# First attention of a two-layer token model: output projection with stationary weights, and work moved between engines

**Trace summary.** How to read it: one execution, slowest core, us unless ns; L and a number is a source line. 1 busy time by engine, 2 the same in 40 slices (tenths; PEclk the granted TensorE clock), 3 DMA queues, 4 the chain that set the end, 5 groups by cost and what they waited for, 6 DMA issues and landing times. The chain is left out here.

```text
span 1996.1 us, 38027 instructions
## 1 busy us (share of the span) xinstructions
PE 1667.5 (84%) x11680; PEld 1232.9 (62%) x11681; DVE 790.9 (40%) x2107; ACT 852.5 (43%) x3258; POOL 676.6 (34%) x766
## 2 busy tenths in 40 slices
PE   7589999999957877788409999999936888769999
PEld 6346666666645665566309999999914454446666
DVE  6645555555533665565320000000045666531111
ACT  1146666666636756665104444444322333211110
POOL 3445555555523455555411111111035243300000
PEclk9689999999987988878559999999967888779999
DMA  5322222222200011010235454455381010000000
GB/s 178 138 63 56 64 62 62 63 56 62 67 29 13 26 32 66 24 66 17 74 126 187 176 182 177 181 185 185 114 213 32 24 47 28 12 16 8 16 16 24
DMA packets 81783, 158.11 MB, mean 79 GB/s; under 512 B 27264, under 2 KB 64448, under 8 KB 73232
## 3 DMA queue, kind: packets, MB, share of 16 engines
q1 hardware_dynamic: 69600, 137.38, 21.8%
q0 software_dynamic: 7760, 13.54, 2.1%
q10 hardware_dynamic: 4352, 6.29, 0.9%
HBM read 101.42 MB, written 17.98 MB: 60 GB/s over the span
## 5 line engine op out<-in xcount | busy, mean ns | idle before, releaser
L1558 PE MATMUL bank<-arena 128*128 128x128 f32 x1760 | 207.8, 277 | 0.0
L1558 PEld LDWEIGHTS bank<-arena 128*128 128x128 f32 x1760 | 203.3, 194 | 0.1
L1570 PE MATMUL bank<-arena 128*128 x880 | 198.9, 379 | 0.0
L1344 ACT ACTIVATE arena<-bank,arena 96x96 f32<-96x96 f32 x512 | 163.8, 346 | 61.7 <-DVE arena L1102 61.2
L709 POOL TENSOR_TENSOR arena<-arena 128x384 f32<-128x384 f32 x128 | 126.9, 998 | 183.9 <-PE bank L541 143.9
L419 ACT ACTIVATE arena<-bank,arena 96x96 f32<-96x96 f32 x512 | 164.5, 336 | 52.1 <-DVE arena L410 50.3
L1641 DVE TENSOR_TENSOR arena<-bank,arena 128x256 f32<-128x256 f32 x55 | 23.4, 425 | 392.8 <-PE bank L1570 392.8
L1570 PEld LDWEIGHTS bank<-arena 128*128 128x128 f32 x880 | 163.2, 190 | 19.8
L1526 POOL DMA_INDIRECT arena<-norm_rows,arena x55 | 52.4, 953 | 356.2 <-DMA arena<-token_list 356.2
L1675 ACT ACTIVATE arena<-bank,arena 128x128 f32<-128x128 f32 x440 | 125.4, 368 | 92.6 <-PE bank L1558 92.6
L1282 POOL TENSOR_TENSOR arena<-arena 96x384 f32<-96x384 f32 x128 | 104.5, 826 | 123.0 <-DVE arena L1106 122.7
(11 more groups left out here) (221 smaller groups left out, 3071.1 us busy)
## 6 DMA issues: line engine op xcount, KB each, us to landing
arena<-in_W1b SPq DMA_DIRECT2D x55, 1028.0 KB, 4.7
arena<-arena SPq DMA_DIRECT2D x512, 48.0 KB, 2.0
arena<-in_W SPq DMA_DIRECT2D x8, 1024.0 KB, 5.8
expert_rows<-arena SPq DMA_DIRECT2D x55, 128.0 KB, 1.7
arena<-in_patches SPq DMA_DIRECT2D x8, 768.0 KB, 4.4
arena<-arena ACTq DMA_DIRECT2D x16, 384.0 KB, 2.9
arena<-arena SPq DMA_DIRECT2D x16, 384.0 KB, 2.9
norm_rows<-arena SPq DMA_DIRECT2D x8, 384.0 KB
```

Source lines behind the costliest of these rows:

```text
L1344: last = nc.scalar.activation(prob2[:, s, b, :], rs.bank(n)[0:T, b * T:(b + 1) * T], ACT.Exp, bias=mx2[:, s, b:b + 1], accum_out=sm2[:, s, ...
L1558: last = nc.tensor.matmul(r1.bank(m)[:, j * P:(j + 1) * P], W1s[:, s % AHEAD, at:at + P], xT[:, s % 2, k, :], start=(k == 0), stop=(k == K ...
L1570: last = nc.tensor.matmul(r2.bank(s)[:, 0:D], midT[:, s % 2, k, :], W2[:, bass.ds(e, 1), k, :], start=(k == 0), stop=(k == KH - 1))
```

**Old kernel.**

| | us |
|---|---|
| median of 3 runs | 1995.3 |
| lowest, highest | 1994.94, 2003.35 |
| the profiled execution, its own time | 1997.92 |
| its span in the profile | 1996.1 |

**Reference program.**

```python
h = h + _L0_attn_ref(_layernorm(h), ...)
h = h + _L0_ffn_ref(_layernorm(h), ...)

def _L0_attn_ref(x, ...):            # b, s, d = 32, 96, 256; H, DH = 16, 64; all float32
    residual = x
    h = (x - mu) * jax.lax.rsqrt(var + LN_EPS) * ln_scale + ln_bias
    c_q = h @ w_down_q.T             # 256 -> 128
    c_kv = h @ w_down_kv.T
    q = (c_q @ w_up_q.T).reshape(b, s, H, DH).transpose(0, 2, 1, 3)
    k = (c_kv @ w_up_k.T).reshape(b, s, H, DH).transpose(0, 2, 1, 3)
    v = (c_kv @ w_up_v.T).reshape(b, s, H, DH).transpose(0, 2, 1, 3)
    q = _apply_rope_subspace(q, DR)
    k = _apply_rope_subspace(k, DR)
    scores = jnp.einsum('bhqd,bhkd->bhqk', q, k) * scale
    attn = jax.nn.softmax(scores, axis=-1)
    out = jnp.einsum('bhqk,bhkd->bhqd', attn, v)
    out = out.transpose(0, 2, 1, 3).reshape(b, s, H * DH)
    return out @ w_out.T + residual
```

**Patch.** The output projection of a chunk keeps `woT` stationary (2 products of 384 columns) where it kept the attention output stationary (4 products of 256 columns). Its result has the model columns on the partitions, so ScalarE copies the sums to `sumT` in step 2, and TensorE turns them back at the end of step 3 (`turn_sums`, eight transposes a group) into two places of the ring, from which VectorE adds them to `h`. The V tile goes ahead of the values in all steps but 1 and 5. The transposed normalised rows are scaled by VectorE straight into `hnT`, at the end of step 7, where ScalarE scaled them into `lnT` in step 6 and a DMA took them to `hnT`. The rows for `zz` and `xres` are made in two parts, in steps 6 and 7, and the statistics are taken in step 4. GpSimd takes the chain of the reciprocal deviations in step 5, behind the normalisation of the probabilities; it was in step 4 and ahead of it.

```diff
--- before.py
+++ after.py
@@ -283,6 +283,7 @@
         swapped = work1.take([P, 2, 2, GT])
         rot = work1.take([P, 2, 2, GT])
         oT = work1.take([P, 2, GT])
+        sumT = work1.take([P, KD, GT])
         w1_loaded = sem("w1_loaded")
 
         work = Space(arena, scratch1, ARENA)
@@ -458,12 +459,14 @@
         swap_in = [[sem(f"swap_in_{x}{s}") for s in range(2)] for x in "qk"]
         LT, LAV = 3, 5
         LEAD = 3
-        DOWN_STEP, LN_OUT_STEP = 4, 6
-        DOWN_M, LN_M, PER_GROUP = 15, 23, 28
+
+        V_LATE = (1, 5)
+        TURN_STEP, DOWN_STEP, LN_OUT_STEP = 3, 4, 7
+        TURN_M, DOWN_M, LN_M, PER_GROUP = 12, 17, 28, 30
         N_START = 12
         ra = ring(0, 2, N_START, groups=1)
         rp = ring(0, 2, PER_GROUP)
-        rf = ring(0, 2, 2, groups=1)
+        rf = ring(0, 2, 4, groups=1)
         rs = ring(2, 2, NH)
         rt = ring(4, 1, NH)
         rv = ring(5, 1, NCH)
@@ -474,7 +477,7 @@
 
         def step_m(c):
 
-            return 3 * c + (2 if c > DOWN_STEP else 0) + (2 if c > LN_OUT_STEP else 0)
+            return 3 * c + (2 if c > TURN_STEP else 0) + (2 if c > DOWN_STEP else 0)
 
         def chunk_of(g, k):
 
@@ -559,14 +562,28 @@
                 def output(g, c):
 
                     pe.wait_ge(o_cols, NCH * g + c + 1)
-                    for b in range(GB):
-                        if c == 0 and b % 2 == 0:
-                            acc.wait_free(pe, g, b // 2)
-                        last = nc.tensor.matmul(acc.bank(b // 2)[0:T, b % 2 * D:(b % 2 + 1) * D],
-                                                oT[:, c % 2, b * T:(b + 1) * T], w["woT"][:, c, :],
-                                                start=(c == 0 and b % 2 == 0), stop=(c == NCH - 1 and b % 2 == 1))
-                        if c == NCH - 1 and b % 2 == 1:
-                            acc.fill(last, b // 2)
+                    for j in range(KD):
+                        if c == 0:
+                            acc.wait_free(pe, g, j)
+                        last = nc.tensor.matmul(acc.bank(j)[:, 0:GT], w["woT"][:, c, j * P:(j + 1) * P],
+                                                oT[:, c % 2, :], start=(c == 0), stop=(c == NCH - 1))
+                        if c == NCH - 1:
+                            acc.fill(last, j)
+
+                def turn_sums(g, items):
+
+                    for j in range(KD):
+                        acc.wait_drained(pe, g, j)
+                    for i in range(2):
+                        r_, gg, m = items[i]
+                        r_.wait_free(pe, gg, m)
+                        for bb in range(2):
+                            b = 2 * i + bb
+                            for j in range(KD):
+                                at = bb * D + j * P
+                                last = nc.tensor.transpose(r_.bank(m)[0:T, at:at + P], sumT[:, j, b * T:(b + 1) * T],
+                                                           ident[:])
+                        r_.fill(last, m)
 
                 def skip(r_, g, ms):
 
@@ -596,15 +613,23 @@
                         proj(gp, kp, 1, (rp, g, step_m(c) + 1))
                     if has(c - 3):
                         output(*chunk_of(g, c - 3))
-                    if has(c - 2):
-                        values(*chunk_of(g, c - 2))
+                    late = c in V_LATE
+                    for turn in range(2):
+                        if turn == late and c < NCH:
+                            if c <= DOWN_STEP or more:
+                                _, f, b = v_part(c)
+                                values_rows(f, b, (rp, g, step_m(c) + 2))
+                            else:
+                                skip(rp, g, range(step_m(c), step_m(c) + 3))
+                        elif turn != late and has(c - 2):
+                            values(*chunk_of(g, c - 2))
                     if c >= NCH:
                         return
-                    if c <= DOWN_STEP or more:
-                        _, f, b = v_part(c)
-                        values_rows(f, b, (rp, g, step_m(c) + 2))
-                    else:
-                        skip(rp, g, range(step_m(c), step_m(c) + 3))
+                    if c == TURN_STEP:
+                        if prev:
+                            turn_sums(g - 1, [(rp, g, TURN_M + j) for j in range(2)])
+                        else:
+                            skip(rp, g, range(TURN_M, TURN_M + 2))
                     if c == DOWN_STEP:
                         if more:
                             latents(g + 1, [(rp, g, DOWN_M + j) for j in range(2)])
@@ -632,7 +657,8 @@
                 with pe.Fori(1, G - 1) as g:
                     body(g, True, True)
                 body(G - 1, True, False)
-                ln_tensor(pe, rf, 0, 2 * G - 1, 0)
+                turn_sums(G - 1, [(rf, 0, j) for j in range(2)])
+                ln_tensor(pe, rf, 0, 2 * G - 1, 2)
 
             @block.vector
             def _(v):
@@ -652,14 +678,40 @@
                         else:
                             r_.drain(ins, m)
 
-                def output(g):
+                def output(g, items):
                     for j in range(2):
-                        acc.wait_filled(v, g, j)
+                        r_, gg, m = items[j]
+                        r_.wait_filled(v, gg, m)
                         rows = h[:, g, 2 * j:2 * j + 2, :]
-                        acc.drain(nc.vector.tensor_tensor(
-                            rows, rows, acc.bank(j)[0:T, :].rearrange("p (b d) -> p b d", b=2), ALU.add), j)
+                        r_.drain(nc.vector.tensor_tensor(
+                            rows, rows, r_.bank(m)[0:T, :].rearrange("p (b d) -> p b d", b=2), ALU.add), m)
                     for j in range(2):
-                        acc.wait_drained(v, g, j)
+                        r_, gg, m = items[j]
+                        r_.wait_drained(v, gg, m)
+
+                def rows_twice(g, l):
+
+                    v.wait_ge(ln_chain, CH * l + CH)
+                    v.wait_ge(ln_out, 2 * l)
+                    for b in range(GB):
+                        last = nc.vector.tensor_scalar(zz[:, b, :], h[:, g, b, :], mv[:, b, 0:1], lnw[:, 6, b:b + 1],
+                                                       ALU.subtract, ALU.mult)
+                    last.then_inc(ln_row, 1)
+
+                def rows_once(g):
+                    for b in range(GB):
+                        nc.vector.tensor_scalar(xres[:, g, b, :], h[:, g, b, :], mv[:, b, 0:1], lnw[:, 1, b:b + 1],
+                                                ALU.subtract, ALU.mult)
+
+                def normal_out(g, l, item):
+
+                    r_, gg, m = item
+                    for k in range(KD):
+                        r_.wait_filled(v, gg, m + k)
+                        r_.drain(nc.vector.tensor_scalar(hnT[:, k, g, :], r_.bank(m + k)[:, 0:GT], gb[:, 1, 0, k:k + 1],
+                                                         gb[:, 1, 1, k:k + 1], ALU.mult, ALU.add), m + k)
+                        r_.wait_drained(v, gg, m + k)
+                        v.sem_inc(ln_out, 1)
 
                 def step(g, c, prev, more):
                     for hh in range(2):
@@ -669,13 +721,16 @@
                             gp, kp = chunk_of(g, c + LEAD)
                             rope(gp, kp, hh, (rp, g, step_m(c) + hh))
                         attention_vector_sum(v, rs, seq, g, 2 * c + hh)
-                    if prev and c == 2:
-                        output(g - 1)
-                    if prev and c == 3:
+                    if prev and c == TURN_STEP:
+                        output(g - 1, [(rp, g, TURN_M + j) for j in range(2)])
+                    if prev and c == 4:
                         ln_vector_stats(h, g - 1, G + g - 1)
                         ln_vector_mean(v, G + g - 1)
-                    if prev and c == 5:
-                        ln_vector_rows(v, h, True, g - 1, G + g - 1)
+                    if prev and c == 6:
+                        rows_twice(g - 1, G + g - 1)
+                    if prev and c == LN_OUT_STEP:
+                        rows_once(g - 1)
+                        normal_out(g - 1, G + g - 1, (rp, g, LN_M))
 
                 def body(g, prev, more):
                     for c in range(NCH):
@@ -690,11 +745,13 @@
                 with v.Fori(1, G - 1) as g:
                     body(g, True, True)
                 body(G - 1, True, False)
-                output(G - 1)
+                output(G - 1, [(rf, 0, j) for j in range(2)])
                 l = 2 * G - 1
                 ln_vector_stats(h, G - 1, l)
                 ln_vector_mean(v, l)
-                ln_vector_rows(v, h, True, G - 1, l)
+                rows_twice(G - 1, l)
+                rows_once(G - 1)
+                normal_out(G - 1, l, (rf, 0, 2))
 
             @block.gpsimd
             def _(pool):
@@ -713,12 +770,12 @@
                     for c in range(NCH):
                         if c + 2 < NCH or more:
```

(38 more changed lines are left out.)

**Forecast.** TensorE was taken to bound the first attention. Savings of 28.3 us (projection) less 9 (transposes) plus 1.4 (GpSimd stall) made about 21 us less: 1974 us predicted, range 1965 to 1987.

**Outcome.** New time over old: 0.9831, so faster.

The changed kernel took 1965.7 us (median of four, 1957.9 to 1970.6) against 1999.3 us for the kernel before beside it (1994.9 to 2005.9): a ratio of 0.9831, 95% interval 0.9803 to 0.9859, about 34 us faster. The profiled execution took 1957.91 us with a span of 1956.1 us. One of 13 executions of the kernel before beside the last two experiments took 5119.2 us, a slow state that is in no ratio here.

What follows compares the result with a forecast made beforehand.

Steps and rivals of the forecast that it cites:

- TensorE bounds the first attention: First attention, 280 to 340 us: TensorE busy 58.75 of 60 us, so time on its queue counts; faster by over 0.5%: 0.85.
- The projection's net worth: Output projection on TensorE: 0.48 us saved in each of 59 chunks, 28.3 us, less 9 us for transposing the sums back.
- moving the norm's output from ScalarE to VectorE lies beside the path: Norm's output in the first attention: the move costs no time, as both engines have idle time left; no gain counted.
- V ahead of the values is worth nothing: V tile in the attention steps: ScalarE gets its copy earlier, TensorE no less work; no gain counted.
- The GpSimd chain: Last group: putting the chain behind the normalisation removes a 1.37 us stall ahead of a turn, counted as 1.4 us.
- The end of the stage: End of the first attention: gains a wait for the turned sums, loses a store; taken as even.
- The strongest way to the other side: Attention steps: exponentials' wait for VectorE's maxima, with late transposes, keeps step length; saving vanishes, turns stay, 2006 us; no separate chance.

Runs made afterwards that it cites:

- the last two experiments: In printed order: changed kernel with ScalarE scaling the norm's output, 1981.3 us; changed kernel with GpSimd's chain ahead of the normalisation, 1983.2 us.

**Why the time came out lower than predicted.**

The measured fall of about 34 us has two parts of nearly the same size. The one that the forecast left out is the order of the work on the other engines: with the old projection in that order the kernel is 18 us faster than before. The new projection, put on top of it, gives the other 16 us; put into the old order it gives nothing that can be measured. The forecast had 19.3 us for the projection and 1.4 for all the rest, so it was too high in one term and far too low in the other. That the time still lies within the range, 0.7 us above its lower end of 1965, is partly luck: the two errors go opposite ways, and the kernel before took 1999.3 us beside the result, where the forecast started from 1995.3. By the measured ratio 1995.3 us would have become 1961.6, outside the range.

**That the time would fall, because TensorE bounds the first attention and the projection streams fewer columns: right, and only in company.** The forecast was 1974 us, 21 us less than the 1995.3 us of the kernel before; the measured time is 1965.7 us, about 34 us less than the 1999.3 us measured beside it, ratio 0.9831. From 280 to 340 us TensorE went from 58.75 busy us in 60 to 60.00. The projection of a chunk fell from 1.82 us to 1.29 us on TensorE's queue (forecast 1.34), and a plain step from 6.60 to 6.13 or 6.17 us (forecast 6.12). The eight transposes that turn a group's sums back take 0.92 us; the forecast had 1.1.

**The projection's net worth, put at 28.3 less 9, 19.3 us: too high, and conditional.** Taken out of the changed kernel, it leaves the second attention beginning at 574.4 us instead of 559.7, and a kernel at a ratio of 0.9911 instead of 0.9831: a difference of 0.8%, about 16 us. A middle group pays 2.5 us (55.90 against 53.40), where the forecast's terms, 0.48 us for each of eight chunks less 1.1 for the transposes, give 2.7. A plain step shrank by 0.43 to 0.44 us and not by 0.48. In the first group the five steps that hold a projection fell from 36.0 to 34.3 us, which the slower steps ahead of them hide in the group's own time (57.60 against 57.43). The last group and the end of the stage, for which the forecast had counted a gain, gave none: 43.68 against 43.61 us for its seven steps, and 26.1 against 26.7 us from the last scores on, since the sums have to be turned there too. And put by itself into the kernel before, with everything else in its old order, the projection with its turned sums gave 2.1 us in the stage and nothing measurable in the kernel (ratio 0.9991, 0.9968 to 1.0015). Its plain steps had shrunk to 6.17 us all the same. The group took 56.96 us instead of 57.23, because three other steps gave it back: 1.43 us over a plain step where the sums are turned, 0.6 us more where the statistics behind the late sums make the maxima late, 0.3 us more where the norm's transposes wait for ScalarE's V copy.

**That moving the norm's output from ScalarE to VectorE lies beside the path, because both engines have idle time, and that V ahead of the values is worth nothing: wrong, and the step that failed.** It is the main cause of the excess. The reordering alone, with the old projection, makes the kernel 18 us faster (ratio 0.9911, 0.9886 to 0.9937) and brings the second attention forward by 20.6 us; the forecast gave it 1.4 us. Of the 20.6 us, 8.0 are the six middle groups, 1.33 us each. In each of these groups TensorE waited for 0.35 and 0.45 us, which is all of its idle time there, and lines of its timeline at a group's steps 6 and 7 show it (start, length, instruction, in brackets the idle time and what ended it):

```profile
277.54 0.49 PE L243 MATMUL bank<-arena 96*128 96x96 f32 x4
277.74 0.59 ACT L745 ACTIVATE arena<-bank 96x512 f32<-96x512 f32 x1 [0.53 <-PE bank L519]
278.23 0.66 ACT L253 ACTIVATE arena<-bank,arena 128x384 f32<-128x384 f32 x1
278.39 0.55 PE L243 MATMUL bank<-arena 96*128 96x96 f32 x4 [0.35 <-ACT arena L745]
...
279.96 0.67 ACTq L259 DMA_DIRECT2D arena<-arena  x1
...
280.74 0.49 ACT L446 ACTIVATE arena<-bank 96x384 f32<-96x384 f32 x1 [0.98 <-ACT arena L253]
...
281.41 0.51 PE L439 MATMUL bank<-arena 96*96 96x96 f32 x4 [0.45 <-ACTq L448]
```

The norm's second transposes wait for the V copy to leave their bank; then ScalarE scales two blocks, issues a store, and only then copies the turned probabilities, for which TensorE waits again. Steps 6 and 7 came to 7.83 and 7.22 us, 1.85 us over two plain steps, of which the transposes themselves are about 0.7; with the reordering alone they came to 13.80 us, 1.25 less, so the two waits cost more than their 0.80 us. The same place in the changed kernel:

```profile
273.89 0.59 ACT L807 ACTIVATE arena<-bank 96x512 f32<-96x512 f32 x1 [0.37 <-PE bank L522]
...
274.60 0.88 PE L243 MATMUL bank<-arena 96*128 96x96 f32 x8
...
275.31 0.68 DVE L711 TENSOR_SCALAR arena<-bank,arena 128x384 f32 x1
...
275.92 0.49 ACT L447 ACTIVATE arena<-bank 96x384 f32<-96x384 f32 x1 [0.72 <-PE bank L440]
```

The V copy is over as the transposes begin, they run through, VectorE takes the output, and ScalarE waits for TensorE and not the other way round. ScalarE had 40.22 busy us in 60, so idle time it had; but its instructions start one after the other, and in that one step a copy that TensorE needs at once stood behind 2.5 us of other work (278.23 to 280.74). Undone one at a time in the changed kernel, with its shorter step, each part costs more than the stall that the old kernel showed: V behind the values 1.4 us a group and a ratio of 0.9883 in place of 0.9831; the norm's output on ScalarE 1.7 us a group and 9.2 us at the end of the stage, 0.9924; GpSimd's chain ahead of the normalisation 1.6 us a group, 0.9882. These prices are not to be added: each is what one part costs with the others in place. What the later statistics and the rows in two parts are worth by themselves was not measured; they are in the 18 us.

The move did not make the work shorter: ScalarE's scaled copy of 384 columns takes 0.67 us and VectorE's 0.66 to 0.68. What counts is whose queue it stands in. ScalarE's plain copy of as many columns takes 0.49 us. The Trainium skill, page "ScalarE: Activation LUTs", section "What ACT_TABLE_LOAD costs", gives 186 ns and 0.833 ns a column, and about 93 ns more for each per-partition scale or bias operand. An estimate by these figures is 0.51 us for the plain copy and 0.69 for the one with both operands, and the trace agrees within 0.02 us.

**The GpSimd chain, forecast as 1.37 us in the last group: right in kind.** The wait is gone and the last group's step 4 fell from 8.17 to 6.43 us, 1.74 us, of which the reordering alone gave 1.30 (to 6.87). Part of it came back a step later: in the changed kernel's last group TensorE waits 1.83 us for GpSimd's normalisation, and that step takes 5.82 us where it took 5.27. What the forecast did not see is that the chain, moved to step 5 at all, had to go behind the normalisation: ahead of it the step takes 7.72 us instead of 6.16.

**The end of the stage, put as even: wrong, by 6.6 us.** From the last scores to the second attention it was 33.3 us and is 26.7. From the last projection's start on it is 17.0 and 14.3 us: the turned sums come in, the store and its landing go, and half of the rows are made beside the transposes. With ScalarE's scaled copies and the store put back into the changed kernel it was 17.1 us. The other 3.9 us lie ahead of that. In the last step of the kernel before, TensorE waited for the copy behind ScalarE's norm output, and the projection after it ran slowly; the window behind it shows the clock:

```profile
564.88 0.85 PE L439 MATMUL bank<-arena 96*96 96x96 f32 x4 [2.27 <-ACTq L448]
...
565.52 3.16 PE L565 MATMUL bank<-arena 128*96 128x256 f32 x8
```

```profile
565.00:570.00 5.00, 4.85 (x32) 3.43 (x32) 0.35 (x2) 3.39 (x18) 1.64 (x2) 0.69 0.18 64
```

After 2.27 us without work the projection took 3.16 us instead of 1.89, at a mean granted clock of 0.69. With the norm's output back on ScalarE in the changed kernel the same thing happens, with 3.13 us of idle time and a clock of 0.50. The changed kernel does not have it here, but it has it once, a step earlier, behind the wait for GpSimd:

```profile
526.95 0.54 PE L440 MATMUL bank<-arena 96*96 96x96 f32 x4 [1.83 <-POOL arena L432]
...
528.96 2.79 PE L568 MATMUL bank<-arena 128*128 128x384 f32 x4
```

```profile
527.00:533.00 6.00, 6.00 (x50) 3.85 (x50) 2.47 (x7) 3.92 (x19) 5.34 (x10) 0.72 0.00 0
```

Its projection takes 2.79 us there instead of 1.48. That wait is still there to be taken away.

**The strongest way to the other side, that VectorE's new waits at two step ends keep the step as long as it was, and 2006 us: did not come, but its kind exists.** (The terms given for it, 1995.3 and 9 us of transposes, add up to 2004 and not 2006.) The wait of the exponentials for the maxima grew only from 5.4 to 6.3 us in 57, since the turned sums are added before the next scores are done: VectorE's adds end at 248.62, and its maxima begin at 248.82. With the projection alone in the old order the late sums do delay the maxima, and the kernel stands still.

The first group gained 4.2 us, and not all of it is the change. Its step 3 fell by 1.85 us, nearly all of it because the clock was at half of full speed, the level of 1.2 GHz, from 134.6 to 138.0 us in that execution of the kernel before and at full speed in the changed one. A run whose first group has the same instructions as the changed kernel's had the slow stretch again and a step of 8.11 us. In step 6 of the kernel before TensorE waited for 1.11 us where it passes over the places in the ring that the norm would take, and by the code it waits there for the V copy to leave its bank. Together with the saved columns that step fell by 1.76 us. The changed kernel passes over them in step 7 and waits for 0.61 us, and with V behind the values again it waits for 1.27. The clock also explains why the group took 55.6 us with the norm's output on ScalarE, which does not touch it: one of its slow stretches of 3.4 us did not come there. What stays open is how much of the first group varies from one execution to the next, as each kernel has one trace.

**What to carry to other kernels.**

When one engine is busy for 98% of the time, look at what makes up the other 2%, in the order of time within one period, and then at the first and the last period and at what follows them. Here two waits a group cost 8.0 us in six groups, and the last group and the end of the stage gave 9.9 us more with the old projection in the new order, together more than the 14.7 us that the new projection then took off the stage. Idle time of another engine says nothing on whether work on it is free; what stands in its queue ahead of the result that the bound engine needs next does. A shorter step takes the slack away under everything that had been fitted into it, so a saving on the bound engine and the placing of the side work have to be changed and measured together: alone the projection gave nothing that can be measured, the reordering alone gave 18 us, and the projection on top of it 16.

**What the runs showed of the hardware.**

- A DMA issued from ScalarE's queue holds that queue for 0.66 to 0.69 us, and the copy behind it began 0.1 to 0.5 us later still. The Trainium skill, page "Trainium Kernel Development and Optimization", section "Key Constraints", says that issuing DMAs from several engines only saves the sequencer's issue time; here that issue time was on the path, as the turn behind it waited.
- Behind 1.83, 2.27 and 3.13 us without work TensorE's granted clock was lower (0.72, 0.69 and 0.50 in the windows behind), and the four instructions of two float32 products of 384 columns then took 2.79 or 2.82 us instead of 1.48. With the projection in an order that made TensorE wait for 2.43 or 2.44 us once in each of the six middle groups, a stretch of 3.4 us at 0.50 followed every one of these waits. With V behind the values a wait of 1.68 us had none behind it, and with the norm's output on ScalarE one of 1.66 us had.
- GpSimd's power operation on 96x4 elements takes 1.0 us, its multiplication of the same size 0.2 us; the chain of seven takes 3.5 us, most of it in the two powers.
